# A recurrent kernel: a POOL unit moved from 15 to 23, ACT's decay for it first in its step, four side groups behind B on PE, and a split a step later on POOL

## The chip, the cores and the metric

One core of a Trainium2 chip. The metric is the device time of one execution in microseconds; the median of the runs stands for a kernel.

## The reference, cut to what matters

Two layers over 8 sequences of 1024 tokens with 128 features. Each layer is a state-space branch times a gated expert branch, added to its input:

```
xn = layernorm(x)
left = silu(conv4(xn @ W_left));  B, C = left @ W_B, left @ W_C      # 16 states each
dt = softplus(...)                                                    # 256 channels
h[t] = exp(dt[t] * A) * h[t-1] + dt[t] * left[t] * B[t]               # per channel and state
y[t] = sum over 16 states of h[t] * C[t]
x = x + (y * silu(gate) @ W_out) * silu(experts(xn))
```

Layer 0's experts are 16 small ones with the best 4 weighted; layer 1 sends every token to one of 8 experts with 512 hidden units. Layer 0 adds D * left to y; layer 1 clips dt to 1e-4..10 and normalizes y * gate.

## The kernel before, in words

**Units.** The 256 channels are two halves of 128 partitions, so a sequence of one layer has 2 x 16 = 32 (half, state) pairs, the units k = 0..31, each a row of 1024 time steps. For each unit:
- PE spreads the state's row of B over 128 partitions into the PSUM buffer `b_ps[k % 2]` (L920; B is held as three bfloat16 parts, `parts`: main, mid and low), called B below. It waits for scan k-2, which frees the buffer. It is issued one step ahead.
- ACT makes the decay exp(dt * A) in one of four SBUF buffers (L954), three steps ahead.
- DVE multiplies `u` = dt * left into `b_ps` in place (the injection, L971), then runs the scan h = decay * h + injection into one of three `hs` buffers (L986).
- SP brings the state's row of C, spread over 128 partitions, 512 KB a unit, into `c_sb`; POOL multiplies hs by it (`weighted`, L993); PE transposes and sums it into `y_ps` (L938), two steps later.
- An injection or a scan of unit k waits for POOL's multiply of unit k-3 or so, by the three `hs` buffers (`third_used`).

**POOL units.** In layer 0, units 7, 11, 15 and 19 (`POOL_UNITS`) are different: SP loads the row of B spread over 128 partitions into decay buffer 3 (`sp_b_row`, issued at step k-3, once scan k-4 is done); POOL multiplies u into it (`pool_inject_of`, L897, in step k-2, behind the multiply of unit k-2); ACT writes the decay into `b_ps` (`act_pool_decay`, L887, in step k-1, once scan k-2 is done); PE makes no B and DVE only scans (L980).

**Bodies.** Each engine runs 18 bodies of 32 steps, `like` = -1..16. The body of sequence g (0 to 7 in layer 0, 8 to 15 in layer 1) holds its units, the front of sequence g+1 (norm, transposes tr, convolution x, gates z, B and C rows proj, dt, silu, softplus, split of B, u) and the back of sequence g-1 (transposes yT, output matmuls out, the add). `FRONT` and `BACK` say at which step each PE group goes, with one of two PSUM banks `side_ps`; `fill` waits until the bank is free, `take` and `taken` until it is full or free again. `plan(like)` is 0 where the next sequence is in layer 0 (`like` -1 to 6), else 1. Layer 1's experts are 15 blocks of 128 tokens; block work on PE stands at every step, YT at even and H at odd ones, in the bodies of sequences 8 to 15.

**Order within a step.** The order is written by hand. On PE (L1236 on): blocks, side groups (`pe_side`), scores, B for unit k+1 (`pe_b`), then turn, values and y; for the steps in `AFTER_B[plan]` the side groups go behind B, for those in `BLOCKS_AFTER_B` the blocks do. On ACT (L1283 on): blocks, back, front, silu, turn, norm, then `act_pool_decay`, `act_core` (the decay of unit k+3) and `act_low`. On DVE: injection k, side work of step k-1, scan k. On POOL: multiply k, injection for unit k+2, `pool_u`, `pool_split`, `pool_front`, norm, back, indirect DMAs.

**The split of B** (`pool_split`, ACT L619 and L621): at step S_REST (19 in layer 0's front, 23 in layer 1's) POOL takes rest = B - main (L1012); a step later ACT makes mid; two steps later POOL takes low = rest - mid (L1017). PE needs it at step 31.

**Softplus of dt**, half c, at steps S_SP (22 and 26 in layer 0's front, 21 and 26 in layer 1's): ACT L638, L640, L641; POOL L1031 a step later; ACT L659 two later; DVE L822 three later; POOL L1034 four later; in layer 1 DVE clips dt (L825) five later, both halves.

Other lines named below: PE L1051 is yT, L1061 out, L538 dt of layer 1, L525 proj, L500 z; ACT L652 takes proj; POOL L435 is the scatter of tokens into blocks (layer 1's front, steps 9 to 12, two a step), L1105 the last add; DVE L712 weights layer 0's expert scores, L1040 takes y, L1076 and L1087 the output.

Of the kernel before, what the change touches and what calls it, by code (L numbers as in the profile page):

```python
# [34 lines left out]
NS = 16  # L35
# [23 lines left out]
def build(nc, T, out):  # L59
    ctx = ExitStack()  # L60
    with ctx:
# [174 lines left out]

        AFTER_B = [{0, 1, 2, 3, 13, 15, 17, 19, 21, 23, 25}, {0, 1, 3, 8, 14, 15, 16, 22}]
        BLOCKS_AFTER_B = {14, 15, 20, 21}
        FIRST_LOGITS, FFN_AT = 11, (12, 2)
# [13 lines left out]
        def layer_at(seq):  # L253
            return None if seq < 0 or seq >= 2 * SEQS else int(seq >= SEQS)
# [193 lines left out]
        S_REST, S_SP, S_U = (19, 23), ((22, 26), (21, 26)), (28, 28)  # L448
        MID, LOW = (0, 2 * NS), (2 * NS, 4 * NS)

# [404 lines left out]

        POOL_UNITS = (7, 11, 15, 19)

# [24 lines left out]
        def act_pool_decay(act, g, k, p, layer):  # L882
            ka = k + 1
            if by_pool(ka, layer):
                c, n = divmod(ka, NS)
                act.wait_ge(scanned, count(g, ka) - 2)
                act.activation(b_ps[ka % 2][:, :], dt[p][:, c, :], ACT.Exp, scale=A[layer][:, c, n:n + 1])\  # L887
                    .then_inc(pool_decay_ready, 1)
# [116 lines left out]
        def pool_split(pool, B, layer, g, q, k):  # L1005
            if k in (S_REST[layer], S_REST[layer] + 2) and B[1] >= 0:
                pool.wait_ge(weighted_ready, count(B[0], k))
            if k == S_REST[layer]:
# [5 lines left out]
                pool.wait_ge(rest_ready, g + 1)  # L1014
            if k == S_REST[layer] + 2:
                pool.wait_ge(mid_ready, g + 1)
                pool.tensor_tensor(parts[q][LOW[layer]:LOW[layer] + 2 * NS, :], rest, mid[:, :], ALU.subtract).then_inc(lo_ready, 1)  # L1017
                pool.wait_ge(lo_ready, g + 1)
# [241 lines left out]
        def _(act):  # L1260
# [22 lines left out]
            def body(g, like):  # L1283
                for k in range(UNITS):
                    if layer_at(like) == 1:
                        act_blocks(act, (g, like), g - SEQS, k)
                    if like >= 1:
                        layer, s = local(g - 1, like - 1)
                        act_back(act, (g, like), layer, s, g - 1, (like - 1) % 2, k)
                    if like + 1 < 2 * SEQS:  # L1290
                        layer, s = local(g + 1, like + 1)
# [13 lines left out]
                    if like >= 0 and like + 1 < 2 * SEQS and k == 0:  # L1305
                        layer, s = local(g + 1, like + 1)
                        act_norm(act, layer, s, g + 1, UNITS)
                    act_pool_decay(act, g, k, like % 2, layer_at(like))
                    act_core(act, g, k, like % 2, like)
# [207 lines left out]
```

## Time and profile before

| | us |
|---|---|
| median of 3 runs (2326.32 to 2335.84) | 2332.49 |
| the profiled execution | 2328.96 |
| its span, first to last instruction | 2327.1 |
| DVE busy | 2053.7 (88%) |
| PE busy | 1901.1 (82%) |
| POOL busy | 1755.0 (75%) |
| ACT busy | 1524.5 (66%) |

Rows of the profile are: line of the kernel, engine, operation, output and inputs by the program's names, shapes; then busy time and mean duration; then the idle time of the engine just before, and what ended it. PE is matmuls, PEld the loads of weights, SPq the DMA queue of SyncE. In the timelines the first number is the start in us from the span's start, the second the duration. In rows of busy time by stretch stand the stretch and its length, the busy us (and instructions) of PE, PEld, DVE, ACT and POOL, the granted clock of PE as a share of 2.4 GHz, the busy share of the DMA engines and GB/s. A body of layer 0 takes some 131 us, one of layer 1 some 144; sequence 4's runs from 617.4 to 748.2, sequence 7's from 1010.8 to 1154.6, sequence 10's from 1441.9 to 1585.8 (by the ends of their last scans).

### The profile page before, as it was taken

What the parts mean: (1) busy time and instruction counts of PE and PEld (TensorE: products, weight loads), DVE (VectorE), ACT (ScalarE), POOL (GpSimd) and SP (SyncE); (2) the same over time, 40 slices, a digit from 0 to 9 for tenths busy, and PEclk for the clock granted to TensorE, in tenths of its full rate; (3) what the DMA queues carried; (4) which work ended last, traced back from release to release, by engine and by line L of the source; (5) the groups of instructions that cost most, each with busy time, mean ns of one, the idle gap of its engine ahead of it and who ended that gap; (6) DMA issues with size and microseconds to landing.
All of it is one profiled execution on the core that took longest, in us unless ns stands there. A gap on an engine that the chain in (4) does not pass through costs nothing.

```text
span 2327.1 us, 34388 instructions
## 1 busy us (share of the span) xinstructions
PE 1901.1 (82%) x10872; PEld 1379.3 (59%) x10872; DVE 2053.7 (88%) x1868; ACT 1524.5 (66%) x3026; POOL 1755.0 (75%) x836
## 2 busy tenths in 40 slices
PE   6687888878787888868598897987989889899785
PEld 3455656555565656545376675766766666666664
DVE  3499898999999898997898998988989899898994
ACT  4657574756657574754758667686776876768553
POOL 0578787888878787887867878778687787877864
PEclk8898998989898998988799898998989989899797
DMA  1344544544444544444466656665566765766672
GB/s 45 127 154 140 171 157 145 172 163 160 153 164 138 172 154 147 166 154 154 152 211 230 205 187 222 211 231 191 194 220 213 232 196 189 226 207 224 199 246 98
DMA packets 193981, 414.05 MB, mean 178 GB/s; under 512 B 21312, under 2 KB 105600, under 8 KB 193792
## 3 DMA queue, kind: packets, MB, share of 16 engines
q1 hardware_dynamic: 187744, 402.46, 52.2%
q0 software_dynamic: 4096, 8.40, 1.2%
q8 instruction: 95, 1.56, 0.3%
q10 hardware_dynamic: 1952, 0.87, 0.1%
q14 instruction: 94, 0.77, 0.1%
HBM read 387.14 MB, written 24.51 MB: 177 GB/s over the span
## 4 chain that ended last, share of the span: by engine, by line
PE 32%; issue 23%; POOL 21%; DVE 14%; ACT 9%; DMA 1%; ACTq 0%; POOLq 0%; DVEq 0%; SPq 0%
POOL weighted L993 13%; PE y_ps L938 7%; PE side_ps L493 6%; DVE b_ps L971 5%; DVE hs L986 5%; PE b_ps L920 3%; PE side_ps L392 3%; PE side_ps L500 2%; PE side_ps L382 2%; POOL decay L897 1%; POOL dt L1034 1%; PE side_ps L538 1%; PE side_ps L1061 1%; PE side_ps L546 1%; POOL u L1025 1%
## 5 line engine op out<-in xcount | busy, mean ns | idle before, releaser
L993 POOL TENSOR_TENSOR weighted<-hs,c_sb 128x1024 f32<-128x1024 f32 x512 | 1230.0, 2406 | 439.0 <-DVE hs L986 357.9
L986 DVE TENSOR_TENSOR_SCAN hs<-decay,b_ps 128x1024 f32<-128x1024 f32 x480 | 1095.7, 2283 | 20.9 <-DVE b_ps L971 0.5
L971 DVE TENSOR_TENSOR b_ps<-u,b_ps 128x1024 f32<-128x1024 f32 x480 | 581.5, 1211 | 87.5 <-PE b_ps L920 72.4
L938 PE MATMUL y_ps<-ident,weighted 128*128 128x128 f32 x4096 | 596.3, 294 | 17.2 <-POOL weighted L993 15.7
L938 PEld LDWEIGHTS y_ps<-ident,weighted 128*128 128x128 f32 x4096 | 527.4, 153 | 104.9 <-issue 30.6
L954 ACT ACTIVATE decay<-dt,A 128x1024 f32<-128x1024 f32 x480 | 548.2, 1145 | 45.9 <-DVE hs L986 43.3
L920 PE MATMUL b_ps<-parts,spread 96*128 96x512 bf16 x960 | 318.7, 416 | 173.1 <-DVE hs L986 159.5
L920 PEld LDWEIGHTS b_ps<-parts,spread 96*128 96x128 bf16 x960 | 83.1, 103 | 276.3 <-DVE hs L986 166.4
L493 PE MATMUL side_ps<-xnT,conv_mm 128*128 128x512 f32 x512 | 237.7, 608 | 0.8 <-ACT xl L606 0.8
L606 ACT ACTIVATE xl<-side_ps,conv_b 128x512 f32<-128x512 f32 x64 | 44.0, 687 | 191.8 <-PE side_ps L493 191.8
L493 PEld LDWEIGHTS side_ps<-xnT,conv_mm 128*128 128x128 f32 x512 | 96.2, 196 | 102.6 <-issue 97.2
L392 PE MATMUL side_ps<-block_xT,expert 128*128 128x128 f32 x960 | 143.5, 299 | 11.8 <-ACT block_y L406 11.8
L392 PEld LDWEIGHTS side_ps<-block_xT,expert 128*128 128x128 f32 x960 | 133.3, 215 | 15.4 <-ACT block_y L406 9.2
L411 ACT ACTIVATE values<-side_ps,expert 128x128 f32<-128x128 f32 x224 | 63.4, 364 | 60.5 <-PE side_ps L392 60.5
L980 DVE TENSOR_TENSOR_SCAN hs<-b_ps,decay 128x1024 f32<-128x1024 f32 x32 | 73.2, 2288 | 33.8 <-POOL decay L897 31.0
L589 ACT ACTIVATE xn<-x_tok,nmr,rstd 128x128 f32<-128x128 f32 x128 | 52.4, 482 | 70.6 <-POOL nmr L596 70.6
L561 PEld LDWEIGHTS side_ps<-values,expert 128*128 128x128 f32 x512 | 71.2, 203 | 32.3 <-ACT expert L691 22.4
L546 PE MATMUL side_ps<-keys,xnT 128*128 128x512 f32 x128 | 73.1, 653 | 18.3 <-ACT dt L631 10.9
L382 PE MATMUL side_ps<-expert,keys 128*128 128x128 f32 x512 | 75.1, 295 | 10.3 <-ACT keys L411 10.3
L404 ACT ACTIVATE block_xT<-side_ps 128x128 f32<-128x128 f32 x120 | 32.9, 274 | 76.1 <-PE side_ps L384 71.9
L561 PE MATMUL side_ps<-values,expert 128*128 128x128 f32 x512 | 72.2, 287 | 12.4 <-ACT expert L691 12.4
L411 ACT ACTIVATE keys<-side_ps,expert 128x128 f32<-128x128 f32 x256 | 72.2, 364 | 12.9 <-PE side_ps L392 12.1
(174 smaller groups left out, 2962.9 us busy)
## 6 DMA issues: line engine op xcount, KB each, us to landing
c_sb<-bc_rows SPq DMA_DIRECT2D x512, 512.0 KB, 3.9
expert<-in_experts SPq DMA_DIRECT2D x120, 578.0 KB, 4.0
decay<-bc_rows SPq DMA_DIRECT2D x32, 512.0 KB, 5.2
block_x<-sorted_x SPq DMA_DIRECT2D x120, 64.0 KB, 2.4
sorted_y<-block_y SPq DMA_DIRECT2D x120, 64.0 KB, 2.2
x_tok<-in_x SPq DMA_DIRECT2D x8, 512.0 KB, 4.1
x_back<-in_x SPq DMA_DIRECT2D x8, 512.0 KB, 5.7
x<-x_back SPq DMA_DIRECT2D x8, 512.0 KB, 3.4
```

The costliest lines, as they stand in the source:

```text
L382: pe.matmul(bank[:, 0:DM], hidden[n % 2][:, m * P:(m + 1) * P], expert[n % 2][:, FF + m * DM:FF + (m + 1) * DM], start=(m == 0), stop=False)
L392: mm = pe.matmul(bank[:, m * P:(m + 1) * P], expert[i % 2][:, m * P:(m + 1) * P], block_xT[i % 2][:, :], start=True, stop=True)
L411: a = act.activation(hidden[i % 2][:, m * P:(m + 1) * P], bank[:, m * P:(m + 1) * P], ACT.Relu, bias=expert[i % 2][:, 2 * FF + m:2 * FF + ...
L493: mm = pe.matmul(bank[:, :], conv_mm[layer][:, c, tap, :], xnT[:, col:col + HALF], start=(tap == 0), stop=(tap == TAPS - 1))
L546: pe.matmul(bank[:, :], xnT[:, TAPS + j * P:TAPS + (j + 1) * P], keys[:, :], start=True, stop=True).then_inc(done, 1)
L561: mm = pe.matmul(bank[:, 0:DM], scoredT[j % 2][:, m * P:(m + 1) * P], values[:, m, :], start=(m == 0), stop=(m == 3))
L920: mm = pe.matmul(b_ps[kb % 2][:, cols], spread[:, n, :], parts[side][:, cols], start=True, stop=True)
L938: mm = pe.matmul(y_ps[:, cols], weighted[third(kr)][:, cols], ident[:, :], is_transpose=True, start=(layer == 1 and n == 0 and j % 4 == 0) ...
L954: act.activation(decay[ka % 4][:, :], dt[p if own else 1 - p][:, c, :], ACT.Exp, scale=A[layer][:, c, n:n + 1]).then_inc(decay_ready, 1)
L971: dve.tensor_tensor(b_ps[k % 2][:, :], u[:, c, :], b_ps[k % 2][:, :], ALU.mult).then_inc(inject_ready, 1)
L986: dve.tensor_tensor_scan(hs[third(k)][:, :], decay[k % 4][:, :], b_ps[k % 2][:, :], 0.0, ALU.mult, ALU.add)\
L993: pool.tensor_tensor(weighted[third(k)][:, :], hs[third(k)][:, :], c_sb[k % 4][:, :], ALU.mult)\
```

## The change

Five edits:
- `POOL_UNITS` holds 23 in place of 15.
- `act_pool_decay` is called first in ACT's step, ahead of blocks, back, front, silu, turn and norm.
- Side groups go behind B at step 4 of plan 0, and at steps 17 and 23 of plan 1.
- Blocks go behind B at step 22.
- The last split, L1017, goes from step 21 to 22 in layer 0's front, and from 25 to 26 in layer 1's.

```diff
-        AFTER_B = [{0, 1, 2, 3, 13, 15, 17, 19, 21, 23, 25}, {0, 1, 3, 8, 14, 15, 16, 22}]
-        BLOCKS_AFTER_B = {14, 15, 20, 21}
+        AFTER_B = [{0, 1, 2, 3, 4, 13, 15, 17, 19, 21, 23, 25}, {0, 1, 3, 8, 14, 15, 16, 17, 22, 23}]
+        BLOCKS_AFTER_B = {14, 15, 20, 21, 22}
...
-        MID, LOW = (0, 2 * NS), (2 * NS, 4 * NS)
+        MID, LOW, S_LOW = (0, 2 * NS), (2 * NS, 4 * NS), (22, 26)
...
-        POOL_UNITS = (7, 11, 15, 19)
+        POOL_UNITS = (7, 11, 19, 23)
...
         def pool_split(pool, B, layer, g, q, k):
-            if k in (S_REST[layer], S_REST[layer] + 2) and B[1] >= 0:
+            if k in (S_REST[layer], S_LOW[layer]) and B[1] >= 0:
                 pool.wait_ge(weighted_ready, count(B[0], k))
...
-            if k == S_REST[layer] + 2:
+            if k == S_LOW[layer]:
                 pool.wait_ge(mid_ready, g + 1)
                 pool.tensor_tensor(parts[q][LOW[layer]:LOW[layer] + 2 * NS, :], rest, mid[:, :], ALU.subtract).then_inc(lo_ready, 1)
...
                 for k in range(UNITS):
+                    act_pool_decay(act, g, k, like % 2, layer_at(like))
                     if layer_at(like) == 1:
                         act_blocks(act, (g, like), g - SEQS, k)
...
                         act_norm(act, layer, s, g + 1, UNITS)
-                    act_pool_decay(act, g, k, like % 2, layer_at(like))
                     act_core(act, g, k, like % 2, like)
```

## Rows read from the trace of the kernel before

**Rows 1.** The page's first line.
```profile
span 2327.1 us, 34388 instructions
```
**Rows 2.** Busy time in three stretches, the bodies of sequences 4, 7, 10.
```profile
617.40:748.20 130.80, 107.37 (x593) 75.59 (x594) 123.10 (x110) 81.71 (x134) 105.92 (x47) 0.90 0.47 158
1010.80:1154.60 143.80, 100.79 (x506) 67.57 (x507) 122.80 (x108) 78.54 (x119) 114.84 (x55) 0.82 0.45 152
1441.90:1585.80 143.90, 125.58 (x764) 94.34 (x763) 132.63 (x120) 107.48 (x243) 113.67 (x59) 0.93 0.65 212
```
**Rows 3.** The page's costliest groups: POOL's multiply, DVE's injection, DVE's scan in POOL units.
```profile
L993 POOL TENSOR_TENSOR weighted<-hs,c_sb 128x1024 f32<-128x1024 f32 x512 | 1230.0, 2406 | 439.0 <-DVE hs L986 357.9
...
L971 DVE TENSOR_TENSOR b_ps<-u,b_ps 128x1024 f32<-128x1024 f32 x480 | 581.5, 1211 | 87.5 <-PE b_ps L920 72.4
...
L980 DVE TENSOR_TENSOR_SCAN hs<-b_ps,decay 128x1024 f32<-128x1024 f32 x32 | 73.2, 2288 | 33.8 <-POOL decay L897 31.0
```
**Rows 4.** Groups by line, the clip.
```profile
L825 DVE TENSOR_SCALAR dt<-dt 128x1024 f32<-128x1024 f32 x16 | 30.3, 1894 | 25.1 <-POOL dt L1034 25.1
```
**Rows 5.** Timeline, sequence 4 around unit 5.
```profile
637.22 1.04 PE L1051 MATMUL side_ps<-ident,zs 128*128 128x128 f32 x8
...
638.09 0.60 PE L920 MATMUL b_ps<-parts,spread 96*128 96x512 bf16 x2
...
638.79 1.23 DVE L971 TENSOR_TENSOR b_ps<-u,b_ps 128x1024 f32<-128x1024 f32 x1 [1.99 <-PE b_ps L920]
```
**Rows 6.** Timeline, sequence 4 around unit 15.
```profile
679.84 2.36 POOL L897 TENSOR_TENSOR decay<-u,decay 128x1024 f32<-128x1024 f32 x1 [0.38 <-DMA decay<-bc_rows]
...
680.39 1.11 ACT L887 ACTIVATE b_ps<-dt,A 128x1024 f32<-128x1024 f32 x1
...
682.23 2.29 DVE L980 TENSOR_TENSOR_SCAN hs<-b_ps,decay 128x1024 f32<-128x1024 f32 x1 [1.10 <-POOL decay L897]
```
**Rows 7.** Timelines of POOL and of DVE, sequence 7, units 15 to 18.
```profile
1079.27 2.36 POOL L897 TENSOR_TENSOR decay<-u,decay 128x1024 f32<-128x1024 f32 x1
...
1081.71 2.29 DVE L980 TENSOR_TENSOR_SCAN hs<-b_ps,decay 128x1024 f32<-128x1024 f32 x1 [7.73 <-POOL decay L897]
...
1092.67 1.23 DVE L971 TENSOR_TENSOR b_ps<-u,b_ps 128x1024 f32<-128x1024 f32 x1 [1.31 <-PE b_ps L920]
```
**Rows 8.** Timelines of POOL and of DVE, sequence 4, units 21 to 26.
```profile
709.11 2.14 POOL L1017 TENSOR_TENSOR parts<-u,mid 32x1024 bf16<-32x1024 f32 x1
...
712.02 2.28 DVE L986 TENSOR_TENSOR_SCAN hs<-decay,b_ps 128x1024 f32<-128x1024 f32 x1
...
721.73 2.37 POOL L993 TENSOR_TENSOR weighted<-hs,c_sb 128x1024 f32<-128x1024 f32 x1 [0.36 <-DVE hs L986]
...
722.68 2.50 DVE L822 SCALAR_TENSOR_TENSOR sp_e<-sp_e,x_tok 128x1024 f32<-128x1024 f32 x1
```
**Rows 9.** The page's DMA issues: the row of B, median to landing last.
```profile
decay<-bc_rows SPq DMA_DIRECT2D x32, 512.0 KB, 5.2
```
**Rows 10.** Timelines of POOL and of DVE, sequence 10, units 25 to 27; last its end.
```profile
1551.96 2.13 POOL L1012 TENSOR_TENSOR u<-proj_rows,parts 32x1024 f32<-32x1024 f32 x1 [0.23 <-POOL weighted L993]
...
1553.29 1.89 DVE L822 SCALAR_TENSOR_TENSOR sp_e<-sp_e,x_tok 128x1024 f32<-128x1024 f32 x1
...
1559.89 2.13 POOL L1017 TENSOR_TENSOR parts<-u,mid 32x1024 bf16<-32x1024 f32 x1
...
1561.17 1.23 DVE L971 TENSOR_TENSOR b_ps<-u,b_ps 128x1024 f32<-128x1024 f32 x1 [0.28 <-PE b_ps L920]
...
1564.43 2.36 POOL L993 TENSOR_TENSOR weighted<-hs,c_sb 128x1024 f32<-128x1024 f32 x1
...
1564.50 2.84 DVE L825 TENSOR_SCALAR dt<-dt 128x1024 f32<-128x1024 f32 x1 [2.10 <-POOL dt L1034]
...
1586.97 0.69 DVE L825 TENSOR_SCALAR dt<-dt 128x1024 f32<-128x1024 f32 x1 [1.32 <-POOL dt L1034]
```
**Rows 11.** Timeline of DVE, sequence 10, injections of units 18 and 24.
```profile
1521.71 1.23 DVE L971 TENSOR_TENSOR b_ps<-u,b_ps 128x1024 f32<-128x1024 f32 x1 [1.23 <-PE b_ps L920]
...
1548.70 1.23 DVE L971 TENSOR_TENSOR b_ps<-u,b_ps 128x1024 f32<-128x1024 f32 x1 [2.28 <-PE b_ps L920]
```

## The prediction

> **What bounds the kernel now.** I read the page first, then busy time by body, then the waits by line, then timelines of a few units. The span is 2327.1 us in an execution of 2328.96 us [rows 1]; the runs shown have a median of 2332.49, so my sum is made against 2329 and the forecast adds 3.5. By body, DVE is busy 123.1 of 130.8 us in a layer-0 body and 132.6 of 143.9 in a layer-1 body, POOL 105.9 and 113.7; in the body of sequence 7, where layer 1's front starts, DVE has only 122.8 of 143.8 [rows 2]. DVE alternates injection (L971) and scan (L986) and is the clock of the loop: POOL's multiply L993 waits 357.9 us for DVE's scans [rows 3]. So I ask of each edit only: does it remove or add idle time or work on DVE? Its idle time has three sources that the change touches: 72.4 us before L971, waiting for PE's B rows; 31.0 us before L980, waiting for POOL's injection L897 [rows 3]; 25.1 us before the clip L825, waiting for POOL's L1034 [rows 4]. I number units k=0..31 in each body.
>
> **B ahead of the transposes at step 4** (sequences 1 to 6; sequence 0 has no back part). PE runs the eight transposes L1051 from 637.22 and only then B for unit 5 (638.09, 0.60); DVE has waited 1.99 us for it [rows 5]. B first means a start at 637.22: 0.87 us sooner. The wait is longer than that, so it all counts: 6 x 0.87 = 5.2 us. The transposes come 0.6 later; they feed the output matmuls of step 7, behind a unit and a half of other work.
>
> **Unit 15 goes from POOL to DVE** (layer 0, 8 bodies). In steady bodies DVE stood idle 1.10 us before that scan for POOL's injection [rows 6]; it now does its own injection, 1.21 us [rows 3]. Net 0.1 lost, 0.8 in seven bodies. PE gets two B matmuls (0.60) [rows 5], in a stretch where it waits for ACT; ACT's decay moves from step 14 (1.11) [rows 6] to step 12, and a DMA of 512 KB [rows 9] leaves the SP queue at step 12. POOL loses 2.36 us there and caught up anyway.
>
> **The same in the body of sequence 7.** There POOL issues eight scatters beside steps 9 to 12 and is far behind: its multiply for unit 13 ends at 1079.3, L897 takes 2.36 more, and DVE stands idle 7.73 us before scan 15 [rows 7]. Without L897 scan 15 runs at once, and the next limit is unit 16's injection, which waits for the multiply of unit 13 (three hs buffers): 1079.3 instead of 1084.0 (1081.71 + 2.29). That is 4.6. The 1.31 us wait for PE at unit 18 [rows 7] goes too, since B is now ahead of z2 at step 17 and PE had time. Later in this body POOL is bound again, with one injection more (unit 23) and one split less ahead of L1034; I take 1.5 of a possible 2.2. Together 7.4.
>
> **Unit 23 goes to POOL** (layer 0). POOL ends the multiply of unit 21 at 709.1, where the last split L1017 stands now [rows 8]. The split moves a step on, the injection takes its place: 709.1 + 2.36 = 711.5. DVE's scan 23 began at 712.02 [rows 8], behind its own injection and a score operation; now it waits for POOL and starts 0.55 sooner, where a full injection would have been 1.2. The B row is now requested at step 20, on SP behind the request for C that waits for the multiply of unit 19, and nothing but the next C row stands behind it; two multiplies and a split (2.4, 2.4 and 2.1) lie between that multiply's end and the injection, 6.9 us, and a row lands in 5.2 [rows 9]. POOL's queue behind it is later by 2.4: split, multiplies 22 to 24 and L1031. The next meeting is DVE's L822, which takes 2.50 us beside POOL's multiply at 721.73 and ends 1.1 after it [rows 8]: the one waits for the other to finish. Now multiply 24 ends about 723.1, DVE comes at 722.1, L822 ends at 724.2 instead of 725.2: gain 1.0. A little later and it would stand behind multiply 25, which is a loss of 1.35. I take 0.75, near the two computed values, in 7 bodies: 5.3. Bounds: -1.35 to +1.0 each.
>
> **The last split a step later in layer 1** (sequences 8 to 14; front of layer 1). POOL's order at the end of step 25 is multiply 25, L1017 (1559.89, 2.13), L1034, multiply 26; DVE waits 2.10 for L1034, then the clip L825 takes 2.84 beside multiply 26 (1564.43, 2.36), ending 0.55 after it [rows 10]. With L1017 behind multiply 26, L1034 and multiply 26 end 2.2 us sooner, and L825 with them. DVE's injection ends at 1562.4 [rows 10], before multiply 26 would (1564.5), so it doesn't cap this. L1017 then falls into POOL's idle time before scan 27. Its reader, PE's B for the next body, is at step 31. 7 x 2.2 = 15.4. What L825 costs lies between 0.69 (alone, at 1586.97) and 2.84 [rows 10]; I keep 2.84, since POOL has the next multiply ready in both orders. The Trainium skill (SBUF — State Buffer, Who interferes with whom) says that such a pair takes a shared port as an exclusive lock, by order of issue, not by shape; by it a DVE that came first would pay 0.69 and the sum would grow by 2.1 a body. The rows agree with a full block, and in them DVE comes second.
>
> **B ahead at steps 17 and 23, blocks behind B at 22** (layer 1). DVE waits for B 1.23 us at unit 18 and 2.28 at 24 [rows 11]. As an upper end all of it is gained: 3.5 x 7 = 25. I take 0: PE's work around unit 18 is only reordered, and unit 22 waits for an ACT decay behind table loads whatever came before; the gain of 24 stops at unit 27, which again waits for B (0.28 at 1561.17 [rows 10]), held by a chain through PE and ACT to POOL's L1012 at 1551.96 [rows 10], which hangs on scan 22.
>
> **ACT's decay first in its step** (steps 6, 10, 18, 22; 28 times). It is 1.11 us ahead of the side work; ahead of it at step 22 would else be three 1024-wide operations, which would make unit 23 late. At 6, 10 and 18 POOL's injection is the later of the two. Lower end: every one holds back a fill that DVE needs, 28 x 1.11 = 31 us lost. I take 0, since ACT waits for PE's fills in those steps.
>
> **Sum:** 5.2 - 0.8 + 7.4 + 5.3 + 15.4 = 32.5. 2329 - 32.5 = 2296.5; against the runs' median 2300.
>
> **Rivals.**
> *The lock decides against DVE or POOL in layer 1.* L1012 starts 1551.96, L822 1553.29 [rows 10]. With B 24 early DVE reaches L822 near 1552; ahead of L1012 it delays POOL by 1.1, and the whole chain to L825. Then 1.1 x 7 is lost: 2308. For it: the two are within 0.3 us. Against it: unit 25's B isn't much earlier. By the rule cited above, whoever comes first goes first; that is this case. Chance 0.15.
> *Unit 23 misses its slot.* L822 behind multiply 25 in the layer-0 bodies: -1.35 instead of +0.75, 2.1 x 7 = 15: 2315. For it: a margin of 1 us in POOL's chain. Chance 0.12.
> *The changes do not carry.* Every body ends in a wait for L1034 of the second half, chained to scan 30; if something ahead of it (ACT's norms) rather than DVE set that time, the gains within bodies vanish: 2332. Against it: DVE is idle only some 8 of 131 us. Chance 0.06. The moves could also do less than they say if POOL were as late for unit 23 as it was for 15; that lies within the second rival.
> *Slower.* ACT's decay at the head of the step waits for scan k-1 with the fills' readers queued behind it; PE's banks come free late, B is late, DVE waits. It decides if ACT reaches the step over a microsecond before that scan ends with side work ready. Priced at 1.11 plus 1.2 of waiting in 28 steps: 65 lost, 33 gained: 2364. Chance 0.03. Against it: the same step's other decay waits for the same scan already.
>
> **Chances and range.** Forecast 0.64, rivals 0.15, 0.12, 0.06, 0.03. About 0.5% (12 us) is what a measurement of this kernel can tell from no change. Faster by more: 0.64 + 0.15 + 0.12 = 0.91; within: 0.06; slower: 0.03. The range reaches up past the second rival to 2318, and down to 2286, for rather more than half of the upper end at units 18 and 24.
>
> **What would show it.** Unit 5's wait near 1.1 instead of 1.99. No 7.73 before a scan in sequence 7. The clip's first wait in layer 1 gone or under 0.2, its duration still near 2.8. L980 waiting about 0.8 for L897 at unit 23. Unit 24 of layer 1 without its 2.28, but a wait at 25 or 27 in its place. L822 of layer 0 at 2 us, not 3. It would be wrong if ACT's waits for scans grew with the moved decay, or if bodies of layer 1 stayed at 144.

## The result, and the profile after

The changed kernel takes 2309.47 us (median of 4 runs, 2308.79 to 2313.18); the kernel before, run beside it, 2334.16. The ratio is 0.9901, 95% interval 0.9885 to 0.9917: 24.7 us faster, where 32.5 were forecast. The profiled execution took 2313.18 us, the slowest of its four and 3.7 over their median, while the profiled one of before, 2328.96, lies 5.2 under 2334.16; so between the two profiles only 15.8 us show, 14.8 of them between the first scan and the last.

The page after: its first line, busy time by engine, and the scan in POOL units, columns as in [rows 3]:

```profile
span 2311.3 us, 34384 instructions
...
PE 1905.5 (82%) x10872; PEld 1383.9 (60%) x10872; DVE 2047.5 (89%) x1868; ACT 1527.2 (66%) x3026; POOL 1763.6 (76%) x836
...
L980 DVE TENSOR_TENSOR_SCAN hs<-b_ps,decay 128x1024 f32<-128x1024 f32 x32 | 73.2, 2288 | 27.7 <-POOL decay L897 20.4
```

DVE is still the busy engine. The wait before its POOL-unit scans fell from 33.8 to 27.7 us, and PE's part of the injection's wait from 72.4 to 60.8 (next fence). But the injection's whole wait rose from 87.5 to 94.1: the profile now names something else beside PE. The groups by line give the first three releasers, and the clip of [rows 4]:

```profile
L971 DVE TENSOR_TENSOR b_ps<-u,b_ps 128x1024 f32<-128x1024 f32 x480 | 582.1, 1213 | 94.1 <-PE b_ps L920 60.8 <-ACT decay L954 21.0 <-issue 7.3
...
L825 DVE TENSOR_SCALAR dt<-dt 128x1024 f32<-128x1024 f32 x16 | 29.3, 1832 | 12.9 <-POOL dt L1034 12.8
```

The clip's wait is halved: the first half's is gone, the second half's stays. The newcomer is "ACT decay L954", 21.0 us where the same view of the kernel before has 6.2.

Busy time in the bodies of sequences 4, 7 and 10, against [rows 2]:

```profile
620.51:749.78 129.27, 105.00 (x592) 73.90 (x592) 122.64 (x110) 81.95 (x134) 106.76 (x47) 0.92 0.46 160
1016.31:1152.42 136.11, 101.12 (x505) 66.66 (x505) 122.63 (x108) 78.22 (x119) 114.88 (x55) 0.83 0.47 161
1434.42:1577.24 142.82, 126.16 (x764) 95.65 (x764) 130.69 (x120) 107.73 (x243) 113.94 (x59) 0.92 0.63 213
```

130.8 became 129.3, 143.8 became 136.1, 143.9 became 142.8.

To see which units pay, I took each unit's period (end of one scan to end of the next) in both profiles and summed the differences over bodies. The output, gain in us, before minus after, all terms over 1 us:

```
sequences 1-6:   unit 5 +4.9   12 -1.8   16 -2.3   17 -8.9   23 +3.6   25 -1.2   26 +1.5
sequence 7:      unit 15 +6.4  16 -2.8   18 +1.4   23 -1.3   24 +2.6   (the body: +7.6)
sequences 8-14:  unit 0 -1.7   3 +7.0    7 -3.9    8 -2.0   12 -6.4
                 unit 18 +2.4  20 -1.5   23 +6.2   24 +4.9   25 -8.7   27 +16.2
```

Each step can now be held against a row.

**Unit 5**, sequence 4, timeline; against [rows 5]:

```profile
639.76 0.60 PE L920 MATMUL b_ps<-parts,spread 96*128 96x512 bf16 x2
...
640.20 1.04 PE L1051 MATMUL side_ps<-ident,zs 128*128 128x128 f32 x8
...
640.47 1.23 DVE L971 TENSOR_TENSOR b_ps<-u,b_ps 128x1024 f32<-128x1024 f32 x1 [1.12 <-PE b_ps L920]
```

B goes first and the wait is 1.12, not 1.99.

**Unit 23 and the score operation behind it**, sequence 4, timeline; against [rows 8]:

```profile
711.58 1.09 ACT L887 ACTIVATE b_ps<-dt,A 128x1024 f32<-128x1024 f32 x1
711.63 2.37 POOL L897 TENSOR_TENSOR decay<-u,decay 128x1024 f32<-128x1024 f32 x1
...
714.03 2.29 DVE L980 TENSOR_TENSOR_SCAN hs<-b_ps,decay 128x1024 f32<-128x1024 f32 x1 [0.77 <-POOL decay L897]
...
724.83 2.02 DVE L822 SCALAR_TENSOR_TENSOR sp_e<-sp_e,x_tok 128x1024 f32<-128x1024 f32 x1
```

ACT's decay stands beside POOL's injection, the scan waits 0.77 for POOL, and L822 takes 2.02 in place of 2.50.

**Sequence 7**, timeline, units 15 and 16; against [rows 7]:

```profile
1080.11 2.29 DVE L986 TENSOR_TENSOR_SCAN hs<-decay,b_ps 128x1024 f32<-128x1024 f32 x1 [0.20 <-POOL weighted L993]
...
1085.11 1.23 DVE L971 TENSOR_TENSOR b_ps<-u,b_ps 128x1024 f32<-128x1024 f32 x1 [2.70 <-POOL weighted L993]
```

The 7.73 is gone, and unit 16 waits 2.70 for the multiply, as the term had it.

**Layer 1**, sequence 10, timeline of DVE and POOL; against [rows 10, 11]:

```profile
1546.01 1.23 DVE L971 TENSOR_TENSOR b_ps<-u,b_ps 128x1024 f32<-128x1024 f32 x1 [1.00 <-PE b_ps L920]
...
1553.69 2.38 POOL L1034 TENSOR_TENSOR dt<-dt,sp_e 128x1024 f32<-128x1024 f32 x1
...
1556.02 2.37 POOL L993 TENSOR_TENSOR weighted<-hs,c_sb 128x1024 f32<-128x1024 f32 x1
1556.19 2.75 DVE L825 TENSOR_SCALAR dt<-dt 128x1024 f32<-128x1024 f32 x1
1558.47 2.46 POOL L1017 TENSOR_TENSOR parts<-u,mid 32x1024 bf16<-32x1024 f32 x1
```

The first half's clip no longer waits, still takes 2.75, and the split stands behind the multiply. The wait that has left unit 24 is at 25: 1.00.

The second half's clip, at the end of the same body:

```profile
1578.56 0.69 DVE L825 TENSOR_SCALAR dt<-dt 128x1024 f32<-128x1024 f32 x1 [1.32 <-POOL dt L1034]
1578.64 2.82 POOL L993 TENSOR_TENSOR weighted<-hs,c_sb 128x1024 f32<-128x1024 f32 x1
```

This clip isn't alone, as the prediction has it for the kernel before: a multiply of POOL starts 0.08 behind it and takes 2.82 instead of 2.37. So the pair is seen in both orders: POOL first, and the clip takes 2.75; DVE first, and the clip takes 0.69 while the multiply pays.

**Unit 17 is what no term had.** Timelines of sequence 4, first before, where unit 15 was POOL's:

```profile
678.31 0.60 ACT L691 ACTIVATE expert<-side_ps 128x512 f32<-128x512 f32 x1
...
679.05 1.13 PE L561 MATMUL side_ps<-values,expert 128*128 128x128 f32 x8 [1.70 <-ACT expert L691]
...
683.86 0.59 ACT L652 ACTIVATE parts<-side_ps 32x512 bf16<-32x512 f32 x1
...
685.47 0.60 PE L920 MATMUL b_ps<-parts,spread 96*128 96x512 bf16 x2
```

and after:

```profile
681.00 0.60 ACT L691 ACTIVATE expert<-side_ps 128x512 f32<-128x512 f32 x1
...
681.74 1.99 PE L561 MATMUL side_ps<-values,expert 128*128 128x128 f32 x8 [2.31 <-ACT expert L691]
...
688.20 0.59 ACT L652 ACTIVATE parts<-side_ps 32x512 bf16<-32x512 f32 x1
...
688.84 0.30 PEld L546 LDWEIGHTS side_ps<-keys,xnT 128*128 128x128 f32 x2 [0.23 <-ACT parts L652]
...
689.80 0.60 PE L920 MATMUL b_ps<-parts,spread 96*128 96x512 bf16 x2
...
690.51 1.23 DVE L971 TENSOR_TENSOR b_ps<-u,b_ps 128x1024 f32<-128x1024 f32 x1 [0.97 <-ACT decay L954]
```

Injection 14 starts at 676.94 before and at 678.59 after, so 1.65 is to be taken off the later times. ACT's silu and its copy L691 then come 1.04 later, by the one decay (1.14) that ACT has more at step 12. PE idles 2.31 instead of 1.70 (0.61 more), and the eight matmuls behind take 1.99 instead of 1.13 (0.86 more). Busy time and granted clock (third number from the end) of the stretch behind the idle time say why, before and then after:

```profile
679.00:680.10 1.10, 1.05 (x9) 1.08 (x10) 1.10 (x1) 0.94 (x1) 0.72 (x2) 1.00 1.01 413
```

```profile
681.70:683.30 1.60, 1.56 (x7) 1.59 (x8) 1.60 (x3) 0.93 (x1) 1.03 (x1) 0.53 0.64 248
```

Before, the clock is granted in full (2.4 GHz); after, it is mostly at the lower level (1.2 GHz). By L652 the lag is 2.7, and PE's B for unit 17 stands behind score2 (L546), which waits for L652. B ends at 690.40, injection 17 starts at 690.51. The profile names ACT's decay as releaser because it ended 0.05 after B; which of the two holds it is a question for an experiment.

### The profile page after: what moved, and what is told of

The parts are those of the page before. It is cut to its first block, busy times and chain, and to the rows that moved or that the text cites. A ratio compares the mean times of both kernels' runs of the same rounds, so it can differ in the third digit from the quotient of the medians.

```text
span 2311.3 us, 34384 instructions
## 1 busy us (share of the span) xinstructions
PE 1905.5 (82%) x10872; PEld 1383.9 (60%) x10872; DVE 2047.5 (89%) x1868; ACT 1527.2 (66%) x3026; POOL 1763.6 (76%) x836
## 4 chain that ended last, share of the span: by engine, by line
PE 37%; issue 20%; POOL 20%; DVE 12%; ACT 9%; DMA 1%; ACTq 0%; POOLq 0%; DVEq 0%; SPq 0%
POOL weighted L993 11%; PE y_ps L938 8%; PE side_ps L493 7%; DVE hs L986 4%; DVE b_ps L971 4%; PE b_ps L920 4%; PE side_ps L392 3%; PE side_ps L500 3%; PE side_ps L382 2%; POOL dt L1034 2%; PE side_ps L1061 1%; PE side_ps L538 1%; PE side_ps L525 1%; POOL u L1025 1%; PE side_ps L561 1%
## 5 line engine op out<-in xcount | busy, mean ns | idle before, releaser
L971 DVE TENSOR_TENSOR b_ps<-u,b_ps 128x1024 f32<-128x1024 f32 x480 | 582.1, 1213 | 94.1 <-PE b_ps L920 60.8
L938 PE MATMUL y_ps<-ident,weighted 128*128 128x128 f32 x4096 | 602.7, 296 | 18.7 <-POOL weighted L993 17.1
L938 PEld LDWEIGHTS y_ps<-ident,weighted 128*128 128x128 f32 x4096 | 532.8, 155 | 101.9 <-POOL weighted L993 29.2
L954 ACT ACTIVATE decay<-dt,A 128x1024 f32<-128x1024 f32 x480 | 548.0, 1145 | 39.0 <-DVE hs L986 36.7
L980 DVE TENSOR_TENSOR_SCAN hs<-b_ps,decay 128x1024 f32<-128x1024 f32 x32 | 73.2, 2288 | 27.7 <-POOL decay L897 20.4
L561 PEld LDWEIGHTS side_ps<-values,expert 128*128 128x128 f32 x512 | 71.5, 205 | 37.3 <-ACT expert L691 28.5
L546 PE MATMUL side_ps<-keys,xnT 128*128 128x512 f32 x128 | 72.4, 648 | 23.0 <-ACT dt L631 15.6
L561 PE MATMUL side_ps<-values,expert 128*128 128x128 f32 x512 | 73.9, 291 | 18.7 <-ACT expert L691 18.7
L382 PE MATMUL side_ps<-expert,keys 128*128 128x128 f32 x512 | 70.6, 283 | 10.6 <-ACT keys L411 10.6
```

The lines of the kernel that those rows point to most:

```text
L382: pe.matmul(bank[:, 0:DM], hidden[n % 2][:, m * P:(m + 1) * P], expert[n % 2][:, FF + m * DM:FF + (m + 1) * DM], start=(m == 0), stop=False)
L561: mm = pe.matmul(bank[:, 0:DM], scoredT[j % 2][:, m * P:(m + 1) * P], values[:, m, :], start=(m == 0), stop=(m == 3))
L938: mm = pe.matmul(y_ps[:, cols], weighted[third(kr)][:, cols], ident[:, :], is_transpose=True, start=(layer == 1 and n == 0 and j % 4 == 0) ...
L954: act.activation(decay[ka % 4][:, :], dt[p if own else 1 - p][:, c, :], ACT.Exp, scale=A[layer][:, c, n:n + 1]).then_inc(decay_ready, 1)
L971: dve.tensor_tensor(b_ps[k % 2][:, :], u[:, c, :], b_ps[k % 2][:, :], ALU.mult).then_inc(inject_ready, 1)
L980: dve.tensor_tensor_scan(hs[third(k)][:, :], b_ps[k % 2][:, :], pool_inject[:, :], 0.0, ALU.mult, ALU.add)\
```

## The experiments

The kernel before was run beside each, with a median of 2333.28 (first four below), 2331.12 (next four), 2334.37 (next three) and 2332.19 (last). Ratios are to it.

**The last split alone.** The kernel before with the S_LOW edit only.

```diff
-            if k == S_REST[layer] + 2:
+            if k == S_LOW[layer]:
```

> The kernel before with nothing but the last split a step later (22 and 26). If L1034 and the clip L825 are freed by it, as forecast, each of sequences 7 to 14 gains 2.1 to 2.3 us at unit 27 and keeps it: 16 to 18 us less than before, near 2317. If the gain is given back at the next body's start by the port and by steps of DVE that move against POOL, 8 to 13 us. If the clip's wait was cover for another wait, nothing.

Measured: 2319.19 (2318.05 to 2322.87), ratio 0.9938 (0.992 to 0.9955): 14.1 us, between the two expectations. By units it gains 16.2 at unit 27 of sequences 8 to 14 and 2.3 in sequence 7, and loses 4.9 at unit 12 of layer 1, far from anything it touches. The term is real. The loss at unit 12 is of the kind that profiles of one kernel differ by (see layer 1, units 3 to 12).

**B ahead at step 4 alone.** The kernel before with one entry more.

```diff
-        AFTER_B = [{0, 1, 2, 3, 13, 15, ...
+        AFTER_B = [{0, 1, 2, 3, 4, 13, 15, ...
```

> The kernel before with nothing but B ahead of the side groups at step 4 of plan 0. Forecast: unit 5's wait for B falls from 2.0 to 1.1 in six bodies, 5 us less than before in all. Rival: the later transposes make units 6 to 8 wait instead, 0 to 1 us.

Measured: 2333.81 (2328.66 to 2343.21), ratio 1.0006 (0.9989 to 1.0022): nothing. Unit 5 gains 5.2 in sequences 1 to 6, exactly the term, and units 11 to 13 lose 4.5; the rival had the loss at units 6 to 8. Timeline, sequence 4, unit 11, a POOL unit:

```profile
667.46 1.11 ACT L887 ACTIVATE b_ps<-dt,A 128x1024 f32<-128x1024 f32 x1
...
668.67 2.29 DVE L980 TENSOR_TENSOR_SCAN hs<-b_ps,decay 128x1024 f32<-128x1024 f32 x1 [1.68 <-ACT b_ps L887]
```

With ACT's decay still last in its step, DVE waits for ACT where before it waited 0.88 for POOL. Unit 11 is 3.2 of the 4.5.

**Unit 15 back.** The changed kernel with the old units.

```diff
-        POOL_UNITS = (7, 11, 19, 23)
+        POOL_UNITS = (7, 11, 15, 19)
```

> The kernel after with units 7, 11, 15, 19 on POOL again. Theory A: unit 15 on DVE is what costs 1 to 2 us at unit 17 in seven layer-0 bodies, since ACT's decay for it now stands at step 12 ahead of silu. Then unit 17 is back at 3.9 (gain 10 over the kernel after), unit 23 loses 0.6 and unit 26 0.3 (7 bodies, loss 6), and sequence 7 loses 7 to 8: in sum 3 to 5 us slower than the kernel after. Theory B: ACT's decay first in its step is what costs at unit 17; then unit 17 stays above 5 here, and the kernel is 13 us slower than the kernel after.

Measured: 2306.51 (2304.78 to 2307.85), ratio 0.988 (0.9861 to 0.9898). Against the changed kernel's profile, in sequences 1 to 6: units 15 to 17 gain 12.0 (1.5, 2.3, 8.3), units 23 and 26 lose 5.7 (3.6, 2.2), unit 25 gains 1.2; sequence 7 loses 5.3. By these units the swap of 15 for 23 pays in sequence 7 alone, and with it the kernel is no faster than without: the median is 3 us higher, though the two intervals overlap. Theory A named the unit and the size, and missed the sum, 3 to 5 us slower.

**What holds unit 17.** The changed kernel with B for unit 17 ahead of score2 at step 16.

```diff
-                    if layer_at(like + 1) == 0:
+                    if layer_at(like + 1) == 0 and k != 16:
                         pe_score(pe, (g, like), k)
...
                     pe_b(pe, g, k, like % 2, like)
+                    if layer_at(like + 1) == 0 and k == 16:
+                        pe_score(pe, (g, like), k)
```

> The kernel after with B for unit 17 ahead of the scores on PE at step 16. Theory A (unit 17 waits for B, which waits behind a score group for ACT's copy of proj0; the profile's naming of ACT's decay as releaser is a near tie): the wait of about 1 us at unit 17 goes, unit 17 takes 3.9 to 4.1, 7 to 10 us less than the kernel after, near 2300. Theory C (the decay itself is what is late, as the row says): unit 17 stays at 5 or more, no change from the kernel after.

Measured: 2310.08 (2308.26 to 2314.74), ratio 0.9897 (0.9879 to 0.9914). Unit 17 gains 8.1 against the changed kernel, so B held it, not the decay that the profile named. Unit 18 loses 4.7, and the median, forecast near 2300, doesn't move. Timeline, sequence 4:

```profile
689.39 1.23 DVE L971 TENSOR_TENSOR b_ps<-u,b_ps 128x1024 f32<-128x1024 f32 x1 [0.27 <-PE b_ps L920]
...
695.40 1.22 DVE L1040 TENSOR_TENSOR zs<-zs,y_ps 128x1024 f32<-128x1024 f32 x1 [0.88 <-PE y_ps L938]
```

PE is late as a whole: with B first, y is late next.

**Where PE's lateness comes from.** The changed kernel, ACT's decay of unit 15 made a step later in bodies 0 to 6, so that it isn't ahead of silu and L691.

```diff
-                    act_core(act, g, k, like % 2, like)
+                    late15 = layer_at(like) == 0 and layer_at(like + 1) == 0
+                    if late15 and k == 13:
+                        act_core(act, g, k, like % 2, like, 2)
+                    if not (late15 and k == 12):
+                        act_core(act, g, k, like % 2, like)
```

> The kernel after, with ACT's decay for unit 15 in bodies 0 to 6 moved from step 12 to step 13, behind silu and the copy of turn0. Theory A1 (the decay at step 12 delays silu, its table load and the turn0 copy by 1.1 us; PE stands idle over 2 us before values0, its granted clock falls to 1.2 GHz, and values0, y and B(16) come 2.7 late): turn0 is copied 1.1 sooner, unit 17 takes 3.9 to 4.2 instead of 5.4 in six bodies and unit 16 3.5: 8 to 11 us less than the kernel after, near 2300. Theory A2 (the extra B of unit 15 on PE is what makes PE late): unit 17 stays above 5, no change.

Measured: 2306.47 (2303.4 to 2311.33), ratio 0.9891 (0.9875 to 0.9906). Units 16 and 17 win back 2.3 and 8.2 in sequences 1 to 6 with unit 15's B still on PE: it is ACT's decay at step 12, not the extra B, that makes the loss. Units 12, 25 and 26 lose 4.4. The median is some 3 us lower where 8 to 11 were expected, and the intervals overlap, so the gain isn't shown in the time.

**The best of both orders.** Units 7, 11, 15, 19 in sequences 0 to 6, and 7, 11, 19, 23 in sequence 7.

```diff
+        def units_of(g):
+            return (7, 11, 19, 23) if isinstance(g, int) and g == SEQS - 1 else POOL_UNITS
```

> The kernel after, but POOL's units are 7, 11, 15, 19 in sequences 0 to 6 and 7, 11, 19, 23 in sequence 7 alone. If the parts read from the traces add up (in sequences 0 to 6 the old units are better by about 9 at units 16 and 17 less 5 at 23 and 26; in sequence 7 the new ones by 5): 5 us less than with the old units throughout, so 2301 to 2302, the best so far. If the gain of sequence 7 is swallowed by waits in sequence 8: 2306.

Measured: 2304.87 (2302.04 to 2307.55), ratio 0.9882 (0.9867 to 0.9898). The expectation was 5 us less than with the old units throughout, and the ratio there is 0.988: missed. In the two profiles sequence 7 keeps its 5 us, and units 3 to 12 of sequences 8 to 14 are 5 us longer.

**Layer 1 without its B edits.** The changed kernel with plan 1 and the blocks as before.

```diff
-        AFTER_B = [{0, 1, 2, 3, 4, 13, ...}, {0, 1, 3, 8, 14, 15, 16, 17, 22, 23}]
-        BLOCKS_AFTER_B = {14, 15, 20, 21, 22}
+        AFTER_B = [{0, 1, 2, 3, 4, 13, ...}, {0, 1, 3, 8, 14, 15, 16, 22}]
+        BLOCKS_AFTER_B = {14, 15, 20, 21}
```

> The kernel after without the edits at steps 17, 22 and 23 of plan 1 (side groups and blocks ahead of B again). Forecast's reading: the waits at units 18, 23 and 24 return, and units 20 and 25 lose less, 0 to 4 us slower than the kernel after. Rival: the 6 us at unit 23, 5 at 24 and 2 at 18 were passed on in full: 10 us or more slower.

Measured: 2315.91 (2305.96 to 2317.85), ratio 0.9927 (0.9908 to 0.9946), in two clusters: two runs near 2306, four at 2315 to 2318. The profile is of the faster cluster. In it units 18, 23 and 24 lose 14.3 in sequences 8 to 14, units 20 and 25 win back 11.0. So these edits are worth 3.3 us in place; in the median it is 6 with intervals that overlap, and the two faster runs lie under the changed kernel. Between these I can't decide. The mean granted clock goes with the clusters: 0.907 and 0.905 in the two faster runs, 0.899 to 0.902 in the four others.

**ACT's decay last again.** The changed kernel with the call back at its old place.

```diff
-                    act_pool_decay(act, g, k, like % 2, layer_at(like))
                     if layer_at(like) == 1:
                         act_blocks(act, (g, like), g - SEQS, k)
...
                         act_norm(act, layer, s, g + 1, UNITS)
+                    act_pool_decay(act, g, k, like % 2, layer_at(like))
```

> The kernel after with ACT's decay for POOL units last in its step again. ACT then does three 1024-wide operations of softplus at step 22 ahead of the decay for unit 23: that decay comes 3 us later and scan 23 with it, 1.5 to 2.5 us in seven bodies, and unit 11 loses 0.5 in six: 12 to 18 us slower than the kernel after. If the order doesn't matter: within 3 us of it.

Measured: 2330.45 (2325.35 to 2335.27), ratio 1.0001 (0.999 to 1.0011): the whole gain of the change is gone, 21 us where 12 to 18 were expected. Its groups by line, then a timeline of sequence 4, unit 23:

```profile
L980 DVE TENSOR_TENSOR_SCAN hs<-b_ps,decay 128x1024 f32<-128x1024 f32 x32 | 73.2, 2288 | 46.6 <-ACT b_ps L887 33.9 <-POOL decay L897 12.7
```

```profile
723.05 2.36 POOL L897 TENSOR_TENSOR decay<-u,decay 128x1024 f32<-128x1024 f32 x1
...
725.04 1.04 ACT L641 ACTIVATE sp_e<-sp_e 128x1024 f32<-128x1024 f32 x1
...
726.14 1.11 ACT L887 ACTIVATE b_ps<-dt,A 128x1024 f32<-128x1024 f32 x1
...
727.70 2.29 DVE L980 TENSOR_TENSOR_SCAN hs<-b_ps,decay 128x1024 f32<-128x1024 f32 x1 [3.03 <-ACT b_ps L887]
```

POOL is done at 725.41; DVE waits until 727.70 for ACT, which first does the softplus. Against the changed kernel unit 23 loses 11.4 and unit 11 4.5 over sequences 1 to 6, and unit 23 another 1.7 in sequence 0.

**Five POOL units.** As the mix, with 23 as a fifth unit in sequences 0 to 6.

```diff
+        POOL_UNITS = (7, 11, 15, 19, 23)
```

> The kernel after with five POOL units, 7, 11, 15, 19 and 23, in sequences 0 to 6, and 7, 11, 19, 23 in sequence 7. If the two parts are independent, as the traces say (unit 15 on POOL is worth 10 us at units 15 to 17, unit 23 on POOL 5 us at 23 and 26), it has both and comes to about 2300, some 5 us less than with the old units in sequences 0 to 6. Rival: POOL, 2.4 us busier per body, is the bound by then and gives it back: 2305 or more.

Measured: 2302.24 (2299.45 to 2303.8), ratio 0.9868 (0.9849 to 0.9887). Its median is the lowest here, and 7 us under the changed one on the same chip, with no overlap of their runs.

**The changed kernel again**, on that chip.

> The kernel after once more, on the chip of the other two runs, as their base: 2309 to 2313, 0.986 to 0.992 of the kernel before.

Measured: 2309.2 (2308.45 to 2314.67), ratio 0.9903 (0.9886 to 0.9921).

**The changed kernel without step 4's entry.**

```diff
-        AFTER_B = [{0, 1, 2, 3, 4, 13, 15, ...
+        AFTER_B = [{0, 1, 2, 3, 13, 15, ...
```

> The kernel after without B ahead of the side groups at step 4. Alone on the kernel before that edit gained 5 us at unit 5 and lost them at units 11 to 13, where ACT's decay for unit 11 came last in its step. If ACT's new order is what lets the gain stand, this kernel is 3 to 5 us slower than the kernel after. If the edit is worth nothing here either, within 1.5 us.

Measured: 2306.81 (2297.97 to 2313.03), ratio 0.9894 (0.9873 to 0.9915). Unit 5 loses 4.9 in sequences 1 to 6; units 12, 13, 16 and 17 win back 13.9 in the profiled run, the fastest of all (2297.97). The entry is worth nothing that can be told in the time. Against the kernel before, units 12 and 13 of sequences 1 to 6 together lose 1.0 to 5.8 us in nine of the ten profiled kernels that have the entry (the tenth, with ACT's decay last, gains 0.3), and gain 0 to 3.7 in the three that haven't: that is where much of unit 5's gain goes.

**Five units without that entry.**

> The version with five POOL units in sequences 0 to 6 (2302.24), without the step-4 entry of AFTER_B[0]. Theory A (the entry's 5 us at unit 5 are given back at units 12 to 17 whatever the rest is): the same within 3 us, 2299 to 2303. Theory B (with unit 15 back on POOL the give-back has gone, and the 5 us at unit 5 stand): 2305 to 2308. Unit 5 is 4.9 longer over sequences 1 to 6 by both; by A units 12, 13 and 26 win at least 4 back.

Measured: 2304.57 (2301.59 to 2308.82), ratio 0.9886 (0.9866 to 0.9906). The two answers disagree. By the ratios, 0.9868 with the entry and 0.9886 without, some 4 us of it stand here, as theory B has it, though the intervals overlap. Unit by unit, against the five units' profile, sequences 1 to 6 lose 5.4 at unit 5 and 3.0 at 26 and win back 5.4 at unit 12 and 2.4 at 13: the entry's gain is given back, as A had it. What the entry is worth with five POOL units stays open.

**The granted clock at units 12, 13, 16 and 17.** The fourteen profiles hold 84 bodies of sequences 1 to 6. Two stretches of the changed kernel, in one execution, from the end of scan 9 to that of scan 13 in sequences 4 and 5; columns as in [rows 2]:

```profile
664.18:678.67 14.49, 10.86 (x62) 7.91 (x62) 13.51 (x10) 12.34 (x15) 13.96 (x6) 1.00 0.45 142
793.68:810.57 16.89, 13.76 (x62) 10.18 (x62) 13.73 (x10) 11.89 (x14) 13.97 (x6) 0.80 0.42 141
```

The instructions are the same; the second had the clock at 0.80, PE was busy 2.90 longer and the stretch took 2.40 longer. This holds throughout: where the granted clock stays at 1.00 between scans 9 and 12 (32 bodies), units 12 and 13 take 7.42 us together; where it falls (52 bodies), 7.53 to 10.03. The longest idle time of PE there lies before z (L500), which waits for DVE's output (L1076), and each of the 52 falls begins after PE went idle. All 60 bodies with the entry at step 4 have 3.03 to 3.10 us of it; of the 24 others 13 have, and 11 have 1.36 to 1.58. The clock fell in 52 of the 73 with the longer time and in none of the 11.

At units 16 and 17, from the end of scan 13 to that of scan 17 in sequence 4: the changed kernel; the one without step 4's entry; then that one's matmuls L561.

```profile
678.67:694.52 15.85, 13.54 (x67) 9.37 (x67) 14.74 (x12) 8.48 (x13) 9.46 (x4) 0.89 0.56 197
```

```profile
670.79:685.56 14.77, 12.14 (x67) 7.69 (x67) 14.63 (x11) 8.47 (x13) 9.44 (x4) 1.00 0.53 185
...
673.83 1.13 PE L561 MATMUL side_ps<-values,expert 128*128 128x128 f32 x8 [2.29 <-ACT expert L691]
```

The second has unit 15's decay at step 12 too, and PE idles 2.29 there as it does 2.31 in the changed kernel. Its clock stays, and units 16 and 17 take the 7.35 us of the kernel before. So it is in four of its six bodies. Over all 84, units 16 and 17 take 7.35 where the clock stays at 1.00 in the 5 us from the start of L561 (44 bodies), and 7.35 to 10.34 where it falls (40), each time after PE went idle before L561. Six of the 40 are of the kernel with B for unit 17 ahead of score2: there the two units lose 1.2 us in sum, where the changed kernel loses 11.2. So a slower PE costs by the B that stands behind it. It fell in all 30 bodies of kernels that have both the decay at step 12 and the entry at step 4, in 2 of 6 with the decay alone, in 8 of 30 with the entry alone, in none of 18 with neither. ACT's decay ahead of the copy thus costs units 16 and 17 nothing where the clock holds; what it costs comes with the clock that falls after PE went idle. What makes it fall in one body and not in another with the same idle time, no run here shows.

**Layer 1, units 3 to 12.** Where kernels differ in nothing that touches these units, they differ by up to 7.5 us there, over seven bodies. The profile of before has the shortest time of all fourteen, 0.4 to 7.5 us under the others; the two kernels with one edit each, neither of which touches these units, are at 5.4 and 6.5. Busy time from the end of scan 2 to that of scan 12, body 8; columns as in [rows 2]. Before:

```profile
1167.94:1211.41 43.47, 41.93 (x258) 29.77 (x257) 41.97 (x61) 22.51 (x48) 26.52 (x15) 1.00 0.64 213
```

After, bodies 8 and 12:

```profile
1165.92:1211.01 45.09, 43.55 (x258) 31.37 (x257) 42.06 (x61) 22.54 (x48) 27.98 (x16) 0.96 0.59 200
...
1738.46:1784.50 46.04, 44.00 (x265) 32.17 (x263) 41.83 (x62) 29.68 (x82) 36.39 (x23) 0.96 0.62 210
```

The changed kernel again, its other profiled execution, body 12:

```profile
1737.50:1782.49 44.99, 41.89 (x258) 29.83 (x257) 43.77 (x61) 29.86 (x82) 34.15 (x23) 1.00 0.63 213
```

In body 8 both executions have 258 matmul records and the same DVE work; at a granted clock of 1.00 PE is busy 41.93 and the stretch takes 43.47, at 0.96 it is busy 43.55 and the stretch takes 45.09: 1.62 more of both, and PE is idle 1.54 in each. In all fourteen profiles body 8 takes 43.45 to 43.47 at 1.00 (four of them) and 44.54 to 46.16 at 0.96 or 0.97 (ten), with 1.42 to 1.67 of idle time on PE: PE is the bound there. Body 12 shows the same within one kernel: the stretch is 1.05 longer in the execution with the clock at 0.96, though DVE has 1.9 us less to do in it (a tiny copy, L767, takes 0.17 there, and 3.00 in the other, where it runs beside POOL's multiply). So this loss isn't the change's.

What the clock turns on, timeline of PE in body 8, before and then after:

```profile
1190.44 0.60 PE L920 MATMUL b_ps<-parts,spread 96*128 96x512 bf16 x2
1192.46 0.63 PE L1051 MATMUL side_ps<-ident,zs 128*128 128x128 f32 x4 [1.42 <-DVE place L794]
1192.93 1.04 PE L938 MATMUL y_ps<-ident,weighted 128*128 128x128 f32 x8
```

```profile
1188.42 0.60 PE L920 MATMUL b_ps<-parts,spread 96*128 96x512 bf16 x2
1190.45 1.09 PE L1051 MATMUL side_ps<-ident,zs 128*128 128x128 f32 x4 [1.42 <-DVE place L794]
1191.33 1.91 PE L938 MATMUL y_ps<-ident,weighted 128*128 128x128 f32 x8
```

The same idle time of 1.42 us, between the same instructions: once the clock stays at its upper level (2.4 GHz), once it falls to the lower (1.2 GHz), and the next matmuls take 1.09 and 1.91 in place of 0.63 and 1.04. The Trainium skill (TensorE: Matmul & The Clock Gate, Part 1: The HAM clock gate) says that the number of slow matmuls at a kernel's start differs from run to run of the same kernel. Here the like is seen in mid-kernel, by the two executions of body 12.

## Why the prediction was right or wrong

The range and the sign held, with 24.7 us against 32.5. Term by term, on the profiles:

- **B at step 4**, 5.2 forecast: 4.7 to 5.2 at unit 5 in all kernels that have it, so the step is right in place, and wrong in its sum. "It all counts" failed: with it alone the time is 1.0006 of before, and without it the changed kernel isn't slower. What takes it back is ACT, late for unit 11 while its decay is last, and the granted clock: with the entry it fell ahead of units 12 and 13 in 45 of 60 bodies, without it in 7 of 24. With five POOL units it stays open how much stands.
- **Unit 15 to DVE**, -0.8 forecast, -10.8 measured in six bodies: this is the step that failed. Unit 15 itself is as forecast (+0.3 in six bodies). The clause "ACT's decay moves from step 14 to step 12" was costed at nothing, and B's matmuls at nothing "in a stretch where it waits for ACT". But PE waits there for ACT's copy, which came 1.04 later; PE's idle time grew (2.31 for 1.70 in sequence 4), the clock fell behind it in all six bodies, and units 16 and 17 lost 11.2 us. Moving the decay alone to step 13 gave 10.6 of it back. The prediction had no term for the clock: in the four bodies without step 4's entry where it held, the moved decay cost 0.00. In the median only some 3 us returned, within the intervals.
- **Sequence 7**, 7.4 forecast, 7.6 measured, and by the stated limits: scan 15 at once, injection 16 held 2.70 by the multiply, together 4.4 at units 14 to 16 for the 4.6; unit 18's wait gone (+1.4 for 1.3); the rest 1.8 for 1.5.
- **Unit 23 on POOL**, 5.3 in seven bodies, that is 0.75 each between the computed +1.0 and -1.35: at units 23, 25 and 26 six bodies gain 0.96 to 1.24 and sequence 5 loses 1.38, 4.8 together. In sequence 5 L822 starts 0.12 behind POOL's multiply and takes 3.36: that is the second rival, met in one body of seven here and in none to two in the other kernels with this unit and ACT's decay first. Both computed values came, and the mean was 0.69; how often the bad one would come, the prediction didn't work out.
- **The last split in layer 1**, 15.4 forecast, 16.2 measured at unit 27, and 14.1 alone in the median. The clip stayed near 2.8 (2.75 in sequence 10), since DVE again came second (1556.19 against POOL's 1556.02). The second half's clip, which the prediction called alone, bears out the rule of the Trainium skill (SBUF — State Buffer, Who interferes with whom) that the order of issue decides who is blocked: where the clip starts 0.08 to 0.10 ahead of a multiply of POOL (98 cases in all profiles) it takes 0.69 to 0.70 and the multiply 2.81 to 2.84; where it starts behind one by up to 0.28 (106 cases) it takes 2.66 to 2.86 and the multiply 2.33 to 2.40. The rival by which L822 delays L1012 did not come: the gain is whole.
- **B edits of layer 1**, 0 forecast: 3.3 in place, 0 to 6 in the median. The meeting at unit 25 takes 8.7 of the 11.1 gained at 23 and 24; the forecast's reason had it at 27.
- **ACT's decay first**, 0 forecast: in sum the L980 of [rows 3] waits 2.5 us for this decay, 2.8 before, but a term of 0 hid what it carries. Without it the change is worth nothing (some 21 us lost): 13.1 are unit 23, which the text named, and 4.5 unit 11, which it did not. The rest lies within what single profiles differ by. (The prediction counts 28 such steps; the eight bodies have 32.) One of its own signs of being wrong did show: ACT now waits 40.5 us for scans before that decay (L887, 0.0 before), and 36.7 instead of 43.3 before its other decays. The kernel isn't slower for it. The edit was not run alone on the kernel before.
- **What no term had**: 5.4 us lost on the profiles in units 3 to 12 of layer 1. It is the clock of these two executions and not the change, and it is near the 5.2 that the profile of before lies under its median. So it can explain why the profiles show less than the medians, not why the medians show less than the forecast.

Profiled, the terms measured are 4.9, -10.8, 7.6, 3.8 (unit 23 in the six bodies), 16.2, 3.3, -2.8 (units 12 and 13 of layer 0), -5.4 and -1.7 (unit 0): 15.1, with 14.8 between the first and last scans of the profiles. The forecast's 32.5 had no 11.2 for units 16 and 17 and no 2.8 for 12 and 13, and against it stand gains that it put at 0 or low; the missing 8 us of the median are of this size, in shares that the runs don't separate further. Without the 5.4, and with 1.0 for unit 23 of sequence 0, the measured terms come to 21.5, against the medians' 24.7. That the total came out inside the range is in part luck: unit 15 to DVE missed its term by 10 us.

## What to carry to other kernels

Where PE waits for another engine, an operation added to that engine lengthens PE's idle time, and the price can be the clock behind it rather than the operation: look at the granted clock of the stretch in every repetition of the body, before and after. Read a wait that the profile lays on one engine together with what else ended within 0.1 us of it, and settle it by reordering one of the two. Cost edits that enable each other as one block, and test each alone as well as taken out: here one edit (B at step 4) was worth 0 alone, and another (ACT's decay first), put at 0, cost some 21 us when it was taken out; the swap of 15 for 23, taken out, cost nothing. Compare a stretch across several executions before its difference is charged to an edit.

## What was not expected of the hardware

The same 1.42 us of PE idle time left the granted clock at 1.00 in one execution and halved it in another, at 1.6 us for a stretch of 45 us in which PE is the bound. In layer 0 the same idle time of 3.0 to 3.1 us was followed by a lower clock in 52 of 73 bodies, and units 12 and 13 cost 7.42 us or up to 10.03 by that alone. One kernel had runs in two clusters 10 us apart (2306 and 2316), the faster one with the higher mean clock; that falls like these are the reason was not tested. Units 3 to 12 of layer 1 differ by up to 7.5 us between profiles, so a single profile can't settle terms under that. A clip that started 0.08 us ahead of POOL's multiply took 0.69 us, and 0.17 us behind one it took 2.75.
